# A two-layer graph network on one core: the last scatters wait tile by tile for the stored chunks, and stores are confirmed one tick behind in place of two

## The chip, the cores and the metric

The kernel runs on one core of one Trainium2 chip. The metric is the device time of one execution in microseconds (us), as the median of several. A core has five engines that run side by side, each with its own instruction stream: TensorE (PE; its weight loads are PEld), VectorE (DVE), ScalarE (ACT), GpSimd (POOL) and SyncE (SP). They wait for one another through semaphores. DMAs that SP issues and indirect DMAs (gather or scatter of rows by a column of indices) that POOL issues run beside them.

## What is computed

There are 100,000 nodes with 64 features and 25,000 edges, sorted by destination. Two residual layers follow each other: `x = x + L0(relu(layernorm(x)))`, then `x = x + L1(relu(layernorm(x)))`. Cut to what matters:

```python
dst = jnp.minimum((100000 * jax.random.uniform(key3, (25000,)) ** 2.0).astype(jnp.int32), 99999)
_o = jnp.argsort(dst, stable=True); src = src[_o]; dst = dst[_o]
def layer(h, W, b):                       # L0, twice
    hs = h * inv_out
    msg = hs[src] * mask[:, None]
    agg = (jax.ops.segment_sum(msg, dst, num_segments=N) + hs) * inv_in
    return jax.nn.leaky_relu(agg @ W + b, negative_slope=0.01)
# L1
w = ssp(ssp(bf @ W1 + b1) @ W2 + b2);  m = node_h[src] * (w * edge_h)
s = jax.ops.segment_sum(m, dst, num_segments=n_nodes)
h = s / jnp.maximum(cnt, 1.0)[:, None]
return ssp(ssp(h @ W3 + b3) @ W4 + b4)
```

A node without incoming edges has no sum over edges: its output depends on its own row alone. The destinations are squares of uniform numbers, so the last destination of the first m of the 25,000 sorted edges is near 100000 (m/25000)².

## The kernel before

The work has two parts that run interleaved. The **dense part** computes every node's output as if it had no edges: the 100,000 rows are cut into `NBLK` = 98 chunks of 1024 rows (`BLOCK`), and each chunk passes a pipeline of five ticks over PE, ACT and DVE. The last operation of a chunk is DVE's `p_ot` at L2090. SP then stores the chunk to `out` (`store_out`, L1848), from a ring of three buffers. SP also fetches the rows of a chunk three ticks ahead (`fetch_x`, L1843).

The **edge part** computes the right rows for the nodes that do have edges. The edges are cut into `T` = 196 tiles of 128, with 2 extra tiles (`T2` = 198), and the tiles into `NO` = 25 octets of `J` = 8. Stages B (edge weights), A, C (layer 0) and D (layer 1) each run over the 25 octets; D leaves the finished rows in SBUF as `res`. POOL gathers source rows for them, one tile per indirect DMA (L2402, L2411), and at the end scatters the 198 tiles of `res` over `out` (L2473). Octet 24, the last, has 6 tiles here.

A scatter must come after the store of every chunk that it writes into. Since the edges are sorted, this takes one number per octet: `chunks_due[o]`, the chunk of the octet's last destination plus one (`step_due`, L853 to L859, on DVE in the first phase), and all 98 for the last octet. SP tells how many chunks are stored: `confirm(c)` (L1850) waits until the DMA of chunk c has landed and adds one to `s_stored`. `CONFIRM` = 2 (L1040) sets how far it lags. POOL loads the octet's number into a register (L2469), waits for `s_stored`, adds one to `s_turn` (L2470), and issues the octet's scatters.

The order of dense work among octets is a fixed table, `parts` (L1042 to L1058): each point of the stages runs some thirds of a tick, and SP acts where a tick begins (m % 3 == 0, L1853 to L1863). Point E, after the last octet, runs the ticks that are left (from chunk 60 or so to the end) back to back. Behind it SP stores the last chunk, confirms the rest, and waits for all scatters.

Of the kernel before, what the change touches and what calls it, by code (L numbers as in the profile page):

```python
# [4 lines left out]
ALU = mybir.AluOpType  # L5
# [5 lines left out]
I32 = mybir.dt.int32  # L11
# [3 lines left out]
J = 8  # L15
# [15 lines left out]
def gnn_kernel(nc, x, src, dst, radial, edge_h, gW1, gb1, gW2, gb2,  # L31
# [4 lines left out]
    T = -(-E // P)  # L36
    SLOTS = T * P
    EL = E - (T - 1) * P
    NO = -(-T // J)
    OCT = J * P  # L40
    W = J * D
    NBLK = -(-N // BLOCK)
# [5 lines left out]
    T2 = T + 2  # L48
# [16 lines left out]
    def nt2(o):  # L65

        return min(J, T2 - o * J)
# [21 lines left out]
    def block_rows(t, c):  # L89

        rows = P if c < NBLK - 1 else PL
        return rows, t[c * BLOCK:c * BLOCK + rows * J, :].rearrange("(p j) d -> p (j d)", j=J)
# [5 lines left out]
    with ExitStack() as ctx:  # L98
        def sb(name, shape, dt=F32):
            return ctx.enter_context(nc.sbuf_tensor(name, shape, dt))  # L100
# [29 lines left out]
        rc_slot = sb("rc_slot", [P, T2])  # L130
        root_rows = sb("root_rows", [P, 2, P])
        out_scale2 = sb("out_scale2", [P, NC])
        chunks_due = sb("chunks_due", [1, NO], I32)
        unsorted = sb("unsorted", [1, 1], I32)


# [1 line left out]
        with ExitStack() as ph:  # L138
# [3 lines left out]
            def sem(name):  # L142
                signals.append(nc.alloc_semaphore(name))
                return signals[-1]
# [149 lines left out]
        with ExitStack() as ph:  # L294
# [51 lines left out]
            lo_f = sb("lo_f", [P, 2, T])  # L346
            hi_f = sb("hi_f", [P, 2, T])
            row_f = sb("row_f", [P, 2, T])
            due_f = sb("due_f", [1, NO], I32)
            dst_last = sb("dst_last", [P, T + 1])  # L350
            prev_col = sb("prev_col", [P, 2])
            carr = sb("carr", [P, 2, P])
# [45 lines left out]
            with nc.Block() as block:  # L398
# [358 lines left out]
                def _(dve):  # L757
                    links = [0]

                    def link(ins):  # L760

                        links[0] += 1
                        ins.then_inc(s_link, 1)
                        dve.wait_ge(s_link, links[0])
# [87 lines left out]

                    def step_due():  # L853

                        link(dve.tensor_copy(due_f[:, 0:NO - 1],
                                             dst_last[0:1, 1:(NO - 1) * J + 1].rearrange("o (n j) -> o n j", j=J)[:, :, J - 1]))
                        link(dve.tensor_scalar(due_f[:, 0:NO - 1], due_f[:, 0:NO - 1], 10, None, ALU.logical_shift_right))
                        dve.memset(chunks_due[:, NO - 1:NO], NBLK)
                        dve.tensor_scalar(chunks_due[:, 0:NO - 1], due_f[:, 0:NO - 1], 1, NBLK, ALU.add, ALU.min)  # L859

                    def step_total():

# [95 lines left out]
                    for n in range(T):  # L958
                        dve.wait_ge(s_hist, n + 1)
                        t = n % GROUP  # L960
# [18 lines left out]
                        if n == 8:  # L979
                            step_outs()  # L980
                            step_due()
# [54 lines left out]
        TICKS = NBLK + 4  # L1036
# [1 line left out]
        HIST_LAST = NO + 2  # L1038
        VS, VG, VX, VOUT = 3, 5, 8, 3
        LEAD = VX - 5  # L1040
        CONFIRM = 2
        A_LAST, C_LAST, D_LAST = NO + 2, NO + 1, NO + 3  # L1042
        points = ([("B", k, i) for k in range(HIST_LAST) for i in range(2)] + [("AC", 0, 0)]
                  + [("C", k, i) for k in range(NO - 2) for i in range(4)] + [("CD", 0, 0)]
# [18 lines left out]
        with ExitStack() as ph:  # L1063
# [109 lines left out]
            s_stored, s_turn, s_sc = sem("s2_stored"), sem("s2_turn"), sem("s2_sc")  # L1173
# [36 lines left out]
            def landed(o, ring, each=1):  # L1210

                return 16 * each * (o // ring + 1)
# [17 lines left out]
            with nc.Block() as block:  # L1230
# [608 lines left out]
                def _(sp):  # L1839
                    def fetch_x(c):  # L1840
                        need(sp, S["o"], c - VX + 1)
                        n, v = block_rows(x, c)
                        sp.dma_start(xin[0:n, c % VX], v).then_inc(s_xin[c % VX], 16)  # L1843

                    def store_out(c):
                        sp.wait_ge(S["o"], c + 1)
                        n, v = block_rows(out, c)
                        sp.dma_start(v, ot[0:n, c % VOUT]).then_inc(s_out[c % VOUT], 16)  # L1848

                    def confirm(c):  # L1850
                        sp.wait_ge(s_out[c % VOUT], landed(c, VOUT))
                        sp.sem_inc(s_stored, 1)

                    def dense(point):
                        for m in parts[point]:
                            c = m // 3
                            if m % 3 == 0:
                                if 0 <= c - 5 < NBLK:
                                    store_out(c - 5)
                                if c + LEAD < NBLK:  # L1860
                                    fetch_x(c + LEAD)
                                if 0 <= c - 5 - CONFIRM < NBLK:
                                    confirm(c - 5 - CONFIRM)  # L1863

                    def edges(to, v, signal, o):
                        if o == NO - 1:
# [38 lines left out]
                    for k in range(HIST_LAST):  # L1905
                        if k + 1 < NO:
                            load_radial(k + 1)
                            fetch_rows(k + 1)
                        dense(("B", k, 0))
                        if k < NO:  # L1910
                            store_seg(k)
                        if 0 <= k - 2 < NO:
                            store_w(k - 2)
                        if 1 <= k + 1 < NO:
                            load_edge_h(k + 1)
                        dense(("B", k, 1))
# [33 lines left out]
                    for k in range(A_LAST):  # L1950
# [5 lines left out]
                        if 0 <= k - 2:  # L1956
                            store_hd(k - 2)
                            store_x1(k - 2)
                    dense(("AC", 0, 0))

                    def fetch_self(o):
# [61 lines left out]
                        dense(("D", k, 3))  # L2023
                    dense(("E", 0, 0))
                    for c in range(TICKS - 5, NBLK):
                        store_out(c)
                    for c in range(TICKS - 5 - CONFIRM, NBLK):
                        confirm(c)
                    sp.wait_ge(s_sc, 16 * T2)

# [361 lines left out]
                def _(pool):  # L2392
# [6 lines left out]
                    for o in range(NO):  # L2399
                        for t in range(nt(o)):  # L2400
                            n = o * J + t
# [64 lines left out]

                    for o in range(NO):
                        pool.wait_ge(S["res"], o + 1)
                        pool.wait_ge(s_stored, pool.value_load(chunks_due[:, o:o + 1], min_val=1, max_val=NBLK))  # L2469
                        pool.sem_inc(s_turn, 1)  # L2470
                        for t in range(nt2(o)):
                            n = o * J + t
                            pool.indirect_dma_start(  # L2473
                                out, bass.IndirectOffsetOnAxis(ap=out_u[:, n:n + 1], axis=0),
                                res[:, n, :], None,
                                bounds_check=last_node, oob_is_err=False).then_inc(s_sc, 16)
# [27 lines left out]
```

## Time and profile before

| | us |
|---|---|
| executions timed | 1841.42, 1834.07, 1841.65 |
| their median | 1841.42 |
| the profiled execution's own time | 1835.7 |
| its span in the profile | 1834.1 |
| POOL busy in the span | 1292.3 |
| PE busy in the span | 1414.2 |
| mean granted TensorE clock (share of full speed) | 0.889 |

Busy time is summed by engine over the span, and the engines overlap. A name with a q (POOLq, SPq) is an engine's sequencer: it waits, loads registers and issues, while the engine itself may still be at work on what was issued before. Positions are us from the start of the span.

### The profile page before, as it was taken

The page shows a single profiled execution, that of the slowest core. Times are in us where ns is not written, and L with a number is a line of the kernel's source. Part 1 is how long each engine was busy: PE and PEld are TensorE (multiplying, and loading weights), DVE is VectorE, ACT ScalarE, POOL GpSimd, SP SyncE. Part 2 cuts the span into 40 slices and gives each one's busy share as a digit, 9 for nine tenths or more (in the row PEclk, how much of TensorE's full clock was granted, in tenths as well). Part 3 has the DMA queues.
Part 4 walks back from the last instruction along what each step waited for, and adds up shares of the span by engine and source line. Part 5 has one row for each costly group of instructions (what it writes and reads, how often), then busy time and mean ns, then how long its engine had stood idle before and what let it go on. Part 6 is the DMA issues. An engine that isn't in the chain of part 4 may idle for free.

```text
span 1834.1 us, 28285 instructions
## 1 busy us (share of the span) xinstructions
PE 1414.2 (77%) x9006; PEld 1119.6 (61%) x9006; DVE 1241.9 (68%) x2997; ACT 838.9 (46%) x1931; POOL 1292.3 (70%) x1211
## 2 busy tenths in 40 slices
PE   3799886567666578888877777877788887779993
PEld 1466555456555456767766666756777776657772
DVE  6999872247657856666667656975676666678883
ACT  0233334456465434444433223434565556566662
POOL 6888776578878877777357777727777567777732
PEclk9899986788798789999979889988898889889997
DMA  1222234667576347787756565855355354334431
GB/s 47 56 63 63 61 70 108 190 190 233 146 211 180 99 107 169 176 184 164 173 150 186 160 172 165 236 156 151 94 146 134 93 146 110 86 96 132 133 117 47
DMA packets 446076, 247.55 MB, mean 135 GB/s; under 512 B 363261, under 2 KB 391228, under 8 KB 445780
## 3 DMA queue, kind: packets, MB, share of 16 engines
q1 hardware_dynamic: 408168, 214.47, 42.8%
q0 software_dynamic: 37760, 31.26, 7.2%
q8 instruction: 74, 1.21, 0.3%
q14 instruction: 74, 0.61, 0.1%
HBM read 155.46 MB, written 91.69 MB: 135 GB/s over the span
## 4 chain that ended last, share of the span: by engine, by line
PE 37%; POOL 20%; issue 10%; ACT 7%; DVE 7%; DMA 1%; POOLq 0%; ACTq 0%; DVEq 0%; SPq 0%
POOL p_cio L2402 13%; POOL p_xs L2411 6%; PE bank_e L1399 5%; PE bank_fl L1388 4%; PE bank_e L1262 4%; PE bank_e L1239 3%; PE bank_d L1262 3%; PE bank_d L1277 2%; PE bank_d L1288 2%; PE bank_e L1492 2%; PE bank_e L1536 2%; PE bank_d L1250 2%; PE bank_e L1453 1%; PE bank_e L1424 1%; PE bank_e L1437 1%
## 5 line engine op out<-in xcount | busy, mean ns | idle before, releaser
L2402 POOL DMA_INDIRECT p_cio<-table_c,row_u x196 | 235.3, 1201 | 82.0 <-issue 59.4
L2411 POOL DMA_INDIRECT p_xs<-table_x,p_code_x x196 | 205.4, 1048 | 111.1 <-issue 57.3
L2473 POOL DMA_INDIRECT out_dram<-p_res,out_u x198 | 203.7, 1029 | 110.7 <-issue 61.8
L522 POOL DMA_INDIRECT p_own<-in_x_dram,p_dst_u x198 | 234.9, 1187 | 64.4 <-issue 60.0
L2411 POOL DMA_INDIRECT p_xs<-table_h,p_code_c x196 | 204.2, 1042 | 99.0 <-issue 59.4
L2411 POOL DMA_INDIRECT p_xs<-in_x_dram,src_u x196 | 203.7, 1039 | 59.7 <-issue 59.7
L620 PE MATMUL bank<-p_hot_hi,p_hot_lo 128*128 128x392 f16 x784 | 153.4, 346 | 20.9 <-DVE p_hot_hi L965 20.4
L620 PEld LDWEIGHTS bank<-p_hot_hi,p_hot_lo 128*128 128x128 f16 x784 | 76.9, 101 | 90.0 <-DVE p_hot_hi L965 34.9
L1262 PE MATMUL bank_d<-gW,p_h1T 128*128 128x128 f32 x784 | 113.4, 292 | 2.7 <-DVE p_h L2084 2.6
L1262 PEld LDWEIGHTS bank_d<-gW,p_h1T 128*128 128x128 f32 x784 | 107.2, 208 | 4.8 <-issue 4.1
L1288 PE MATMUL bank_d<-p_hsT,gW 128*128 128x512 f32 x196 | 103.6, 610 | 4.0 <-ACT p_hsT L1616 4.0
L1399 PE MATMUL bank_e<-p_y,p_seg 128*128 128x64 f32 (+1 forms) x784 | 102.7, 289 | 0.0
L1399 PEld LDWEIGHTS bank_e<-p_y,p_seg 128*128 128x128 f32 x784 | 102.2, 210 | 0.2
L2050 DVE TENSOR_REDUCE p_var<-p_sq 128x8 f32<-128x512 f32 x98 | 67.0, 683 | 45.1 <-ACT p_sq L1634 44.2
L2084 DVE SCALAR_TENSOR_TENSOR p_h<-bank_d,p_rel 128x512 f32<-128x512 f32 x98 | 67.3, 687 | 37.4 <-PE bank_d L1303 34.9
L1616 ACT ACTIVATE p_res<-bank_e 128x512 f32<-128x512 f32 (+2 forms) x75 | 44.2, 590 | 99.4 <-PE bank_e L1239 90.4
L1649 ACT ACTIVATE p_rel<-bank_d 128x512 f32<-128x512 f32 x98 | 58.2, 594 | 53.7 <-PE bank_d L1291 52.2
L1388 PE MATMUL bank_fl<-p_seg,p_y 128*128 128x100 f32 x392 | 77.4, 352 | 0.0
L1239 PE MATMUL bank_e<-ident,p_hs 128*128 128x128 f32 x392 | 66.9, 298 | 11.9 <-DVE p_hs L2063 9.2
L1303 PE MATMUL bank_d<-bias,ones 65*128 65x512 bf16 x98 | 40.0, 408 | 46.5 <-ACT p_rel L1654 46.5
L1634 ACT ACTIVATE p_sq<-p_xT 128x512 f32<-128x512 f32 x53 | 33.2, 627 | 81.7 <-DVE p_xT L2074 81.6
L1364 PE MATMUL bank_e<-p_res 128*128 128x198 f16 x196 | 25.6, 283 | 56.3 <-DVE p_res L2176 56.3
(383 smaller groups left out, 3836.0 us busy)
## 6 DMA issues: line engine op xcount, KB each, us to landing
p_seg<-seg_d SPq DMA_DIRECT2D x72, 512.0 KB, 5.3
p_xin<-in_x_dram SPq DMA_DIRECT2D x97, 256.0 KB, 3.0
out_dram<-p_ot SPq DMA_DIRECT2D x97, 256.0 KB, 2.1
p_res<-in_edge_attr_dram SPq DMA_DIRECT2D x24, 512.0 KB
p_res<-dst_rows SPq DMA_DIRECT2D x24, 512.0 KB, 6.4
seg_d<-p_seg SPq DMA_DIRECT2D x24, 512.0 KB, 6.4
table_h<-p_res SPq DMA_DIRECT2D x48, 256.0 KB, 5.8
table_x<-p_res SPq DMA_DIRECT2D x48, 256.0 KB, 2.6
```

The source lines that it names most:

```text
L522: pool.indirect_dma_start(own[:, o % VO, t * D:(t + 1) * D], None, x, bass.IndirectOffsetOnAxis(ap=dst_u[:, n:n + 1], axis=0), bounds_chec ...
L620: last = pe.matmul(bank[b][:, 0:HC], hot_lo[:, n % GROUP, b // 2, (b % 2) * P:(b % 2 + 1) * P], hot_hi[:, n % GROUP, b // 2, :], start=Fal ...
L1239: last = pe.transpose(e0[:, q * P:(q + 1) * P], rows[:, q * P:(q + 1) * P], ident[:])
L1262: pe.matmul(to[:, q * P:(q + 1) * P], rows[:, q * P:(q + 1) * P], w[:], start=(q == 0), stop=False, skip_group_check=True)
L1288: pe.matmul(d2[:], gW1_2[:], hsT[:], start=True, stop=False, skip_group_check=True)
L1388: last = pe.matmul(fl[:, at:at + 4 * (REPEAT // 2)].rearrange("p (r t k) -> p r t k", t=2, k=2), rows(q), seg[:, g % VS, 2 * q:2 * q + 2, ...
L1399: last = pe.matmul(e3[:, t * D:to], seg[:, g % VS, t, :], y[:, o % 2, t // 2, at:at + to - t * D], start=(t == 0), stop=False, skip_group_ ...
L2050: dve.tensor_reduce(var[:], sq[:].rearrange("p (t d) -> p t d", d=D), AX_X, ALU.add).then_inc(S["var"], 1)
L2084: dve.scalar_tensor_tensor(h2[:], d3[:], SLOPE, rel2[:], ALU.mult, ALU.add).then_inc(S["h2"], 1)
L2402: pool.indirect_dma_start(cio[:, n, :], None, table_c, bass.IndirectOffsetOnAxis(ap=row_u[:, n:n + 1], axis=0), bounds_check=last_c, oob_i ...
L2411: pool.indirect_dma_start(xs[:, g % VG, t * D:(t + 1) * D], None, table, bass.IndirectOffsetOnAxis(ap=rows[:, n:n + 1], axis=0), bounds_ch ...
L2473: pool.indirect_dma_start(out, bass.IndirectOffsetOnAxis(ap=out_u[:, n:n + 1], axis=0), res[:, n, :], None, bounds_check=last_node, oob_is ...
```

## The change

POOL's wait is made per tile in octets 23 and 24 (14 tiles) and stays per octet elsewhere; `chunks_due` therefore holds a number per tile. SP confirms a chunk one tick after its store in place of two, and does so ahead of the next store.

```diff
@@ buffers
-        chunks_due = sb("chunks_due", [1, NO], I32)
+        chunks_due = sb("chunks_due", [1, T2], I32)
-            due_f = sb("due_f", [1, NO], I32)
+            due_f = sb("due_f", [1, T - 1], I32)
@@ step_due (DVE, first phase)
-                        link(dve.tensor_copy(due_f[:, 0:NO - 1],
-                                             dst_last[0:1, 1:(NO - 1) * J + 1].rearrange("o (n j) -> o n j", j=J)[:, :, J - 1]))
-                        link(dve.tensor_scalar(due_f[:, 0:NO - 1], due_f[:, 0:NO - 1], 10, None, ALU.logical_shift_right))
-                        dve.memset(chunks_due[:, NO - 1:NO], NBLK)
-                        dve.tensor_scalar(chunks_due[:, 0:NO - 1], due_f[:, 0:NO - 1], 1, NBLK, ALU.add, ALU.min)
+                        link(dve.tensor_copy(due_f[:], dst_last[0:1, 1:T]))
+                        link(dve.tensor_scalar(due_f[:], due_f[:], 10, None, ALU.logical_shift_right))
+                        dve.memset(chunks_due[:, T - 1:T2], NBLK)
+                        dve.tensor_scalar(chunks_due[:, 0:T - 1], due_f[:], 1, NBLK, ALU.add, ALU.min)
@@
-        CONFIRM = 2
+        CONFIRM = 1
@@ dense (SP)
                             if m % 3 == 0:
+                                if 0 <= c - 5 - CONFIRM < NBLK:
+                                    confirm(c - 5 - CONFIRM)
                                 if 0 <= c - 5 < NBLK:
                                     store_out(c - 5)
                                 if c + LEAD < NBLK:
                                     fetch_x(c + LEAD)
-                                if 0 <= c - 5 - CONFIRM < NBLK:
-                                    confirm(c - 5 - CONFIRM)
@@ behind point E (SP)
                     for c in range(TICKS - 5, NBLK):
+                        confirm(c - CONFIRM)
                         store_out(c)
-                    for c in range(TICKS - 5 - CONFIRM, NBLK):
+                    for c in range(NBLK - CONFIRM, NBLK):
                         confirm(c)
@@ scatters (POOL)
                         pool.wait_ge(S["res"], o + 1)
-                        pool.wait_ge(s_stored, pool.value_load(chunks_due[:, o:o + 1], min_val=1, max_val=NBLK))
-                        pool.sem_inc(s_turn, 1)
                         for t in range(nt2(o)):
                             n = o * J + t
+                            if o >= NO - 2 or t == 0:
+                                due = n if o >= NO - 2 else n + J - 1
+                                pool.wait_ge(s_stored, pool.value_load(chunks_due[:, due:due + 1], min_val=1, max_val=NBLK))
+                                pool.sem_inc(s_turn, 1)
                             pool.indirect_dma_start(
```

No DMA changes its place on SP's queue; only the waits between them move. On POOL the program ends, before the change, with octets 23 and 24 as two runs of scatters (8 and 6), each behind one load of `chunks_due` and the two register instructions that go with it (written ISA here):

```order
L2469 TENSOR_LOAD chunks_due
L2469 ISA x2
L2473 DMA out_dram<-p_res,out_u 100000x64 x8
L2469 TENSOR_LOAD chunks_due
L2469 ISA x2
L2473 DMA out_dram<-p_res,out_u 100000x64 x6
L1230 UNCONDITIONAL_BRANCH
```

With the change, POOL comes to the first tiles of octet 23 behind the eight scatters of octet 22:

```order
L2475 DMA out_dram<-p_res,out_u 100000x64 x8
L2473 TENSOR_LOAD chunks_due
L2473 ISA x2
L2475 DMA out_dram<-p_res,out_u 100000x64
L2473 TENSOR_LOAD chunks_due
L2473 ISA x2
L2475 DMA out_dram<-p_res,out_u 100000x64
```

Each of the last 14 scatters now has a load, its register instructions, a wait and a `s_turn` of its own ahead of it: 12 such groups more than before.

## Rows read from the trace of the kernel before

**Rows 1.** The page: busy tenths in 40 slices of the span.
```profile
PE   3799886567666578888877777877788887779993
POOL 6888776578878877777357777727777567777732
```
**Rows 2.** Chain that ended last, from 1809 us: start, length (us), what.
```profile
1810.72 0.70 DVE p_ot L2090
...
1811.44 2.05 DMA out_dram<-p_ot
...
1813.54 0.02 POOLq L2470
...
1814.27 0.98 POOL out_dram L2473
...
1825.85 0.98 POOL out_dram L2473
```
**Rows 3.** Timeline of POOL: octets 21, 22 and 23 start (idle before in brackets).
```profile
1742.95 0.98 POOL L2473 DMA_INDIRECT out_dram<-p_res,out_u  x1 [3.02 <-SPq L1852]
...
1776.08 0.98 POOL L2473 DMA_INDIRECT out_dram<-p_res,out_u  x1 [22.82 <-SPq L1852]
...
1809.12 0.98 POOL L2473 DMA_INDIRECT out_dram<-p_res,out_u  x1 [22.73 <-SPq L1852]
...
1818.13 0.98 POOL L2473 DMA_INDIRECT out_dram<-p_res,out_u  x1 [0.30 <-issue]
1819.41 0.98 POOL L2473 DMA_INDIRECT out_dram<-p_res,out_u  x1 [0.30 <-issue]
```
**Rows 4.** Timeline of SP: stores of chunks 81, 92, 95 and 96.
```profile
1741.26 0.34 SPq L1848 DMA_DIRECT2D out_dram<-p_ot  x1
...
1793.33 0.33 SPq L1848 DMA_DIRECT2D out_dram<-p_ot  x1
...
1805.09 0.33 SPq L1848 DMA_DIRECT2D out_dram<-p_ot  x1
1807.92 0.33 SPq L1848 DMA_DIRECT2D out_dram<-p_ot  x1
```
**Rows 5.** POOL's sequencer at L2469, 1775 to 1782 us (ns; start).
```profile
L2469 POOLq TENSOR_LOAD <-chunks_due x1: 289/289/289, 1779.2 to 1779.2; - x1
L2469 POOLq SEQ_ASSERT  x1: 18/18/18, 1779.7 to 1779.7; - x1
```
**Rows 6.** The same line, whole span (ns min/median/max); L2470, 1775 to 1782 us.
```profile
L2469 POOLq TENSOR_LOAD <-chunks_due x25: 285/291/577, 1507.2 to 1812.2; - x25
...
L2470 POOLq EVENT_SEMAPHORE  x1: 17/17/17, 1775.3 to 1775.3; - x1
```
**Rows 7.** Windows: PE, PEld, DVE, ACT, POOL busy (count), PEclk, DMA share, GB/s.
```profile
1742.00:1753.50 11.50, 11.18 (x80) 8.30 (x80) 9.79 (x22) 7.13 (x16) 8.18 (x8) 1.00 0.46 156
1753.50:1776.00 22.50, 21.98 (x152) 15.84 (x151) 18.50 (x45) 15.64 (x35) 0.00 (x0) 1.00 0.34 109
```
**Rows 8.** The end of the program, L1230: sequencers.
```profile
L1230 POOLq DRAIN  x1: 17388/17388/17388, 1816.5 to 1816.5; - x1
L1230 SPq COMPARE_BRANCH  x1: 38/38/38, 1828.0 to 1828.0; - x1
```
**Rows 9.** Line L1848, whole span; SP's own waits (us, times, longest).
```profile
DMA to landing us min/median/max: 2.0/2.1/6.0
...
SPq L1848 <- DVE p_ot L2090: 456.4, 71, 18.2
```
**Rows 10.** Timeline of SP, two stores that follow each other closely.
```profile
1079.58 0.58 SPq L1848 DMA_DIRECT2D out_dram<-p_ot  x1
...
1082.61 1.42 SPq L1848 DMA_DIRECT2D out_dram<-p_ot  x1
```
**Rows 11.** Timeline of DVE in the first phase; own-row gathers of POOL.
```profile
41.95 0.26 DVE L846 CAST out_u<-p_next_f 128x196 uint32<-128x196 f32 x1
...
43.39 0.20 DVE L859 TENSOR_SCALAR chunks_due<-p_due_f 1x24 int32<-1x24 int32 x1
...
L522 POOL DMA_INDIRECT p_own<-in_x_dram,p_dst_u x198: 992/1042/3418, 17.0 to 311.0; - x198
```

## Prediction

> **What bounds the kernel now.** I read the busy slices first. PE is at 9 of 10 almost to the end of the span, POOL at 7; but in the last slice, the last 46 us, both are low (3 and 2) [rows 1]. A change to the last scatters can only act there, so the chain of waits was read next, from 1809 us [rows 2]. DVE makes the last chunk (its last operation ends at 1811.42), the store is issued at 1811.44 and lands 2.05 us later, and POOL's sequencer passes its last wait at 1813.54. From there on nothing but scatters stands in the chain, a new one every 1.287 us, the last at 1825.85 and 0.98 long, so it ends at 1826.83. The span ends at 1834.1.
>
> The chain hides one thing, and the timeline of POOL shows it [rows 3]. Octet 23, the second to last, starts only at 1809.12, after 22.73 us idle, and POOL then issues 8 + 6 = 14 scatters without a pause: 13 pitches of 1.287 us from 1809.12 give 1825.85. The scatter at 1814.27, the first behind the last wait in the chain, is the fifth of the fourteen, not the first of the last octet. So **the end is set by octet 23's wait plus 14 scatters**, and the final wait at 1813.54 costs nothing: octet 24's first scatter follows octet 23's last at the normal pitch, 1818.13 to 1819.41. Octets 21 and 22 wait in the same way, 3.02 and 22.82 us.
>
> Why octet 23 waits so long follows from the law of the destinations. Tile 191, its last, ends near 100000 (192·128/25000)² = 96.6 thousand, in chunk 94, and with CONFIRM = 2 that chunk is told of only when the store of chunk 96 has been issued, at 1807.92 [rows 4]. The rule can be tried on octet 21: its last tile, 175, ends in chunk 79, so the store of chunk 81, at 1741.26, should free it. It starts at 1742.95. Between stores of chunks 81 and 92 lie 52.07 us, 4.73 us a tick.
>
> **The per-tile wait in octets 23 and 24.** By the same law tiles 184 to 191 end in chunks 87 to 94, tile 192 in 95, 193 in 96 and 194 in 97; 195 to 197 wait for all 98. That is one tile a tick, 1.29 us of POOL's work in every 4.73, so no backlog builds. Chunk 95 is stored at 1805.09 and 96 at 1807.92 [rows 4]; with the landing of 2.05 us [rows 2] and 0.8 us from the sequencer's step to the scatter on the engine (1775.3 to 1776.08 [rows 3, 6]), tile 192 goes at 1807.9 and tile 193 at 1810.8. Both are over by 1811.8. **Four scatters are left for the final wait, in place of ten.** The wait itself ends where it did, 1813.54. The first of the four starts at 1813.54 + 0.78 = 1814.3, the fourth ends at 1814.3 + 3 × 1.287 + 0.98 = 1819.2. Against 1826.83 that is 7.7 us earlier, six pitches.
>
> **The twelve added loads.** Each tile now costs the sequencer a load, a register operation and an assertion: 0.55 us from the load's start (1779.2) to the assertion's end [rows 5]. The issue of a scatter costs it 3.9/8 = 0.49 us (from 1775.3, L2470, to the load at 1779.2 behind eight of them [rows 5, 6]). Together 1.04 us, under the 1.287 that the scatter takes on the engine, so they hide. Of 25 loads the slowest took 577 ns against 291 in the middle [rows 6]; with that one the sum is 1.32 us, 0.04 too long. Ends: nothing, and three restarts of the wait-to-engine path between the last four scatters, 3 × (1.04 + 0.78 − 1.287) = 1.6 us. I take nothing, since the row of the median load is the nearest. The Trainium skill (DMA: Bandwidth & Descriptors, Latency and other measured facts) gives a `tensor_load` a floor of about 600 ns, which speaks against a load per tile: by it a tile would take 1.35 us and the four scatters 0.2 us more, a gain of 7.5. This trace has a median of 291 ns and a maximum of 577, both below that floor, so the rows decide.
>
> **CONFIRM = 1, and the confirmation ahead of the store.** It brings forward the releases before the last: octets 21 and 22 go some 8 us earlier, and tiles 184 to 193 depend on it. With the old lag chunk 95 is told of only behind the issue of the last store, 1811.44 + 0.34, so tiles 192 and 193 would start at 1812.6 and 1813.9 and push the last four to 1815.2: 0.9 us of the 7.7. What it adds: SP now waits for the landing of chunk k before it waits for chunk k+1's result. A store lands after 2.1 us in the middle, 6.0 at most, and in 71 of 98 stores SP stands waiting for DVE anyhow, 456 us in all [rows 9]. In the tail stores come 2.83 us apart at the closest (1805.09 to 1807.92 [rows 4]) and land in 2.05. The closest pair elsewhere that I found is 1079.58 and 1082.61, 3.03 apart [rows 10]. Ends: nothing, and (6.0 − 3.03) = 3.0 us for one such pair, which the ring of three output buffers still covers. I take nothing. If that cover were gone, DVE's `p_ot` would be late next.
>
> **Scatters beside the dense ticks.** Eight of them now run where POOL was idle. PE was busy 11.18 of 11.50 us with scatters beside it and 21.98 of 22.50 without [rows 7]: 97.2% and 97.7%. Nothing.
>
> **step_due.** Three DVE operations grow from 24 to 195 elements. A copy of 196 took 0.26 us where one of 24 takes 0.20 or less [rows 11]: 0.1 us each, 0.3 in all, and the first phase goes by POOL's 198 gathers, which run to 311 us [rows 11]. Nothing; if that cover were gone, 0.3 us.
>
> **What lies behind the last scatter.** 1834.1 − 1826.8 = 7.3 us. SP's wait for the scatters is over at 1828.0, but POOL's DRAIN, begun at 1816.5, lasts 17.39 us, to 1833.9 [rows 8]. I take it as tied to the last scatter's end (7.1 us after it) and so kept whole.
>
> **Sum.** −7.7, with ends −8.0 and −6.1. On the profiled execution: 1835.7 − 7.7 = 1828.0. That execution is 5.7 us below the median of 1841.42, and the four known times (with 1834.07 and 1841.65) are no narrow group; their mean is 1838.2. A new median can lie anywhere in it: from the old median the sum gives 1833.7, from the mean 1830.5. I say 1831.0.
>
> **Rivals.**
> 1. *The loads and waits do not hide.* The last four scatters go at 1.82 us each in place of 1.287. For it: no row shows four single waits in a row. Against: 0.30 us idle at every octet's border where the semaphore was ready, the same as inside. Gain 6.1: 1832.5.
> 2. *The DRAIN is a span of its own.* If its 17.39 us count from its start and not from the last scatter, then it starts behind the last issue, 1813.54 + 3 × 1.04 + 0.49 = 1817.2, 0.7 us later than the 1816.5 of before, and the kernel ends 0.7 us later: the change would buy nothing. Time 1838.9 from the mean. For it: nothing shows what the DRAIN waits for between 1828.0 and 1833.9. Against: such a fixed length would be chance.
> 3. *SP becomes the bound, slower.* In stage C SP is behind; in 27 of 98 stores it did not wait for DVE [rows 9]. If the confirmation holds it there for the rest of a landing, 3.0 us each and on the path, that is 81 us, 1838.2 + 81 − 7.7 = 1911.5. It decides from 17 us in sum (the 7.7 and the 9.2 that count as a change), 0.6 us at each. Against: in those stretches SP comes to its next store many microseconds after the last, with 3.03 as the least found, and a median landing is 2.1.
> 4. *The change does not do what it says*: a tile's number is too high, and octet 23 still comes late. The law of the destinations leaves 0.3 of a chunk for tile 194 only, which changes no tile's place. It would be one or two scatters more behind the last wait, 1.3 to 2.6 us; it is counted with rival 1.
>
> **How the numbers follow.** Forecast 0.80, rivals 1 and 4 together 0.08, rival 2 0.05, rival 3 0.04, and 0.03 for what no row names. About 0.5%, 9.2 us, is what a measurement of this kernel can tell from no change; faster then means under 1832.2. My sum of 7.7 is less than that, but the old median stands at the upper end of its own times. In the forecast case I put 0.58 under 1832.2: 0.46. Rival 1 adds 0.03 and the nameless 0.01: faster 0.50, slower 0.04 (rival 3), same 0.46. The range runs from 1834.07 less 8.0, 1826.0, to 1841.65 less 6.1, 1835.6, and up to 1837.0 to take in part of rival 2; some 0.15 is left out.
>
> **What would show it.** Octet 22 should start near 1768 and tiles 184 to 193 stand apart, about 4.7 us each; four scatters should follow the last `p_ot`'s landing by 0.8 us at a pitch of 1.29, and the last end 7.7 us nearer to the landing than before. The span should end 7.3 us later than the last scatter. More than four scatters behind the landing, a pitch over 1.4, a longer rest behind the last scatter, or stores that SP issues late after `p_ot` would each make the prediction wrong in that step.

## The result and the profile after

| | us |
|---|---|
| before, 7 executions | median 1836.32 (1834.07 to 1841.65) |
| changed, 7 executions | median 1828.32 (1822.60 to 1831.70) |
| ratio, with 95% interval | 0.9943 (0.9923 to 0.9963) |
| profiled execution's span | 1828.7 (before 1834.1) |

The change is faster by 0.57%, 10.5 us with an interval from 6.8 to 14.1. The ratio is that of the means (1837.8 and 1827.3); the medians differ by 8.0. The timeline of SP in the changed kernel gives the issue of the last store:

```profile
1813.74 0.34 SPq L1847 DMA_DIRECT2D out_dram<-p_ot  x1
```

The timeline of POOL gives the scatters; octet 22 begins with the first row, then come tiles 184 and 189, and tiles 192 to 197:

```profile
1770.08 0.98 POOL L2475 DMA_INDIRECT out_dram<-p_res,out_u  x1 [19.26 <-SPq L1851]
...
1780.81 1.45 POOL L2475 DMA_INDIRECT out_dram<-p_res,out_u  x1 [0.30 <-issue]
...
1798.47 0.98 POOL L2475 DMA_INDIRECT out_dram<-p_res,out_u  x1 [3.75 <-SPq L1851]
...
1810.23 0.98 POOL L2475 DMA_INDIRECT out_dram<-p_res,out_u  x1 [2.72 <-SPq L1851]
1813.08 1.48 POOL L2475 DMA_INDIRECT out_dram<-p_res,out_u  x1 [1.87 <-SPq L1851]
1816.63 0.98 POOL L2475 DMA_INDIRECT out_dram<-p_res,out_u  x1 [2.07 <-SPq L1851]
1817.92 0.98 POOL L2475 DMA_INDIRECT out_dram<-p_res,out_u  x1 [0.30 <-issue]
1819.20 0.98 POOL L2475 DMA_INDIRECT out_dram<-p_res,out_u  x1 [0.30 <-issue]
1820.49 0.98 POOL L2475 DMA_INDIRECT out_dram<-p_res,out_u  x1 [0.30 <-issue]
```

Two executions differ by more than the change: here the dense part ended later, the last store at 1813.74 against 1811.44 [rows 2]. So the end is read from that store, which takes the drift out. Call the stretch from the issue of the last store to the end of the last scatter **the tail**. Before it was 1826.83 − 1811.44 = 15.39 us [rows 2]; now it is 1820.49 + 0.98 − 1813.74 = 7.73, which is 7.66 less. With 2.3 us of drift in the other direction it gives the 5.4 by which the spans differ. Four scatters start behind the final wait where ten did, at an unchanged pitch of 1.287.

What follows the last scatter did not change. The line of the program's end:

```profile
L1229 POOLq DRAIN  x1: 8740/8740/8740, 1819.8 to 1819.8; - x1
```

The DRAIN is 8.74 us long and not 17.39 [rows 8], and ends 7.02 us behind the last scatter as before. From that scatter to the end of the span 7.26 us are left, again as before (7.26).

The cost of the loads and waits, from the changed kernel's line L2473 (whole span) and SP's own waits:

```profile
L2473 POOLq TENSOR_LOAD <-chunks_due x37: 283/288/560, 1506.6 to 1818.6; - x37
```
```profile
SPq L1847 <- DVE p_ot L2090: 403.2, 70, 17.8
SPq L1851 <- DMA out_dram<-p_ot: 60.2, 46, 1.8
```

There are 37 loads where there were 25. SP now waits 60.2 us for landings, at most 1.8 at a time, and 53 us less for `p_ot` (456.4 in [rows 9]): most of the new wait is taken out of an old one.

### The profile page after: what moved, and what is told of

Same layout as the page of the kernel before. It is cut to its first block, busy times and chain, and to the rows that moved or that the text cites. A ratio compares the mean times of both kernels' runs of the same rounds, so it can differ in the third digit from the quotient of the medians.

```text
span 1828.7 us, 28333 instructions
## 1 busy us (share of the span) xinstructions
PE 1413.2 (77%) x9006; PEld 1119.8 (61%) x9006; DVE 1242.7 (68%) x2997; ACT 839.4 (46%) x1931; POOL 1295.6 (71%) x1211
## 3 DMA queue, kind: packets, MB, share of 16 engines
q8 instruction: 74, 1.21, 0.3%
## 4 chain that ended last, share of the span: by engine, by line
PE 37%; POOL 19%; issue 10%; DVE 7%; ACT 7%; DMA 1%; POOLq 0%; ACTq 0%; DVEq 0%; SPq 0%
POOL p_cio L2402 13%; POOL p_xs L2411 6%; PE bank_e L1398 5%; PE bank_fl L1387 4%; PE bank_e L1261 4%; PE bank_e L1238 3%; PE bank_d L1261 3%; PE bank_d L1276 2%; PE bank_d L1287 2%; PE bank_e L1535 2%; PE bank_e L1491 2%; PE bank_d L1249 2%; PE bank_e L1452 1%; PE bank_e L1423 1%; PE bank_e L1436 1%
```

## Experiments

The tail is read in each one's own profile, so it is free of drift. The ratios of e1 to e4 are to the same 27 executions of the kernel before (median 1835.76). In each of e2 to e9 the edit is to the changed kernel. e5 to e9 were timed once each (1824.71, 1820.88, 1831.35, 1820.61 and 1823.10), which says nothing of them in a spread of over 10 us; they are read from their profiles alone.

### e1: the changed kernel again

No edit.

> The changed kernel once more, to size the gain and its spread. Theory A (the gain is six scatters behind the last landing and nothing else): 7.7 us, ratio 0.9958; from the issue of the last store to the end of the last scatter 7.7 us again. Theory B (the earlier confirmation also moves something earlier in the kernel): the ratio stays near 0.994, 10 us or more, while this stretch is the same 7.7 us; the dense part or the D stage then ends sooner in its profile than in that of before.

Measured: tail 7.74 us; median 1826.74 of 10 executions, ratio 0.9953 (0.9932 to 0.9974), 8.6 us. With the first seven it makes 17 executions against 34 of before, and their means differ by 9.1 us, give or take 2.3. The 7.7 of theory A lies inside that, and so does the 10 of theory B, so the times do not choose between them. The dense part gives B no support: its last store is at 1808.73 here, 1813.74 in the first profile and 1811.44 before, so it moves to both sides.

### e2: per-tile waits alone

```diff
-        CONFIRM = 1
+        CONFIRM = 2
@@ dense (SP), and the same behind point E
-                                if 0 <= c - 5 - CONFIRM < NBLK:
-                                    confirm(c - 5 - CONFIRM)
                                 if 0 <= c - 5 < NBLK:
                                     store_out(c - 5)
                                 if c + LEAD < NBLK:
                                     fetch_x(c + LEAD)
+                                if 0 <= c - 5 - CONFIRM < NBLK:
+                                    confirm(c - 5 - CONFIRM)
```

> Per-tile waits with the old lag (CONFIRM = 2, confirmation behind the store). Theory A: chunk 95 is told of only behind the issue of the last store, so tiles 192 and 193 run into the final wait: tile 192 starts 1.2 us behind that issue, six scatters follow one another, and the stretch from the last store's issue to the end of the last scatter is 1.2 + 5 x 1.287 + 0.98 = 8.6 us (before 15.4, changed 7.7): gain 6.8 us. Theory B: it loses what the earlier confirmation gave earlier in the kernel, 3 us or more on top, ratio near 0.998.

The timelines of SP (last store) and of POOL (tiles 191 to 193, and the last):

```profile
1816.32 0.34 SPq L1847 DMA_DIRECT2D out_dram<-p_ot  x1
```
```profile
1814.00 0.98 POOL L2474 DMA_INDIRECT out_dram<-p_res,out_u  x1 [1.85 <-SPq L1851]
1817.53 0.98 POOL L2474 DMA_INDIRECT out_dram<-p_res,out_u  x1 [2.55 <-SPq L1851]
1818.82 0.98 POOL L2474 DMA_INDIRECT out_dram<-p_res,out_u  x1 [0.30 <-issue]
...
1823.96 0.98 POOL L2474 DMA_INDIRECT out_dram<-p_res,out_u  x1 [0.30 <-issue]
```

Tile 192 starts 1.21 us behind the store's issue, six scatters follow one another, tail 8.62 (expected 8.6). Median 1828.02 of 6, ratio 0.9950 (0.9932 to 0.9968). B's ratio of 0.998 lies outside: without the earlier confirmation nearly all of the gain is still there.

### e3: the earlier confirmation alone

```diff
-                            if o >= NO - 2 or t == 0:
-                                due = n if o >= NO - 2 else n + J - 1
+                            if t == 0:
+                                due = min(n + J - 1, T2 - 1)
```

> CONFIRM = 1 ahead of the store, with one wait per octet everywhere. Theory A: octet 23 starts when chunk 94 has landed, some 7 us ahead of the last store's issue, and is just over when the last store has landed; six scatters then follow: the stretch from the last store's issue to the last scatter's end is 3.1 + 5 x 1.287 + 0.98 = 10.5 us, gain 4.9 us. The two halves alone would give 6.8 + 4.9 = 11.7, more than both together, because both take the same scatters out of the end. Theory B: most of the measured gain is here, 8 us or more.

SP's last store, then POOL: octet 23 starts, and the last scatter:

```profile
1813.90 0.34 SPq L1847 DMA_DIRECT2D out_dram<-p_ot  x1
```
```profile
1806.67 0.98 POOL L2475 DMA_INDIRECT out_dram<-p_res,out_u  x1 [26.01 <-SPq L1851]
...
1823.40 0.98 POOL L2475 DMA_INDIRECT out_dram<-p_res,out_u  x1 [0.30 <-issue]
```

Octet 23 starts 7.2 us ahead of that issue and its 14 scatters run without a pause: tail 10.48 (expected 10.5). Median 1830.36 of 12, ratio 0.9964 (0.9950 to 0.9978), 6.6 us; the 4.9 of A is inside, the 8 of B is inside too. The tails size the halves: 15.39 − 8.62 = 6.8 for tiles alone, 15.39 − 10.48 = 4.9 for the confirmation alone, 7.7 for both. They overlap by 4.0 us, as A says: both take the same scatters out of the end. A tail says nothing of what happens ahead of it, so against B stands e2, not e3.

### e4: one scatter out of the tail

```diff
-                        for t in range(nt2(o)):
+                        for t in ([nt(o)] + list(range(nt(o))) + [nt(o) + 1] if o == NO - 1 else range(J)):
                             n = o * J + t
                             if o >= NO - 2 or t == 0:
-                                due = n if o >= NO - 2 else n + J - 1
+                                due = (P - 1 if n == T else n) if o >= NO - 2 else n + J - 1
```

> Changed kernel, with the scatter of tile 196 (rows of nodes whose edges begin tiles 0 to 127, so none beyond chunk 42) put first in octet 24, waiting for the number of tile 127. Theory A: three scatters in place of four behind the final wait, the stretch from the last store's issue to the last scatter's end is 7.73 - 1.29 = 6.4 us, 1.3 us faster than the changed kernel. If the four scatters are held by something else than their count, the stretch stays at 7.7.

```profile
1812.25 0.34 SPq L1847 DMA_DIRECT2D out_dram<-p_ot  x1
```
```profile
1806.33 0.98 POOL L2475 DMA_INDIRECT out_dram<-p_res,out_u  x1 [0.30 <-issue]
...
1815.15 0.98 POOL L2475 DMA_INDIRECT out_dram<-p_res,out_u  x1 [2.07 <-SPq L1851]
1816.43 0.98 POOL L2475 DMA_INDIRECT out_dram<-p_res,out_u  x1 [0.30 <-issue]
1817.72 0.98 POOL L2475 DMA_INDIRECT out_dram<-p_res,out_u  x1 [0.30 <-issue]
```

The first line is SP's last store, the others are POOL's tiles 196, 194, 195 and 197. Tile 196 goes at 1806.33 in a gap that was idle, and three are left: tail 6.46, a pitch less. Median 1827.07 of 12, ratio 0.9950 (0.9935 to 0.9965). Its interval clears 1, so it beats the kernel before; from the changed kernel no timing can tell it, only the tail does (1.27 us).

### e5: the confirmation behind the store, still one tick late

The edit is e2's in SP's order, with CONFIRM left at 1.

> Changed kernel with CONFIRM = 1, but the confirmation of a chunk stands behind the next chunk's store and fetch, as before the change. Theory A: tile 193 then starts 1.2 us behind the issue of the last store in place of 0.7 ahead of it, and is over just as the final wait ends: the stretch to the last scatter's end stays 7.7 us, so the place of the confirmation buys nothing, only the count does. Rival: tile 193 is late enough to push the four, 8.0 us or more.

Tail 7.73 in one profile. The last store is issued at 1808.12, and tiles 193 and 194 follow:

```profile
1809.33 0.98 POOL L2474 DMA_INDIRECT out_dram<-p_res,out_u  x1 [2.54 <-SPq L1851]
1811.00 0.98 POOL L2474 DMA_INDIRECT out_dram<-p_res,out_u  x1 [0.69 <-issue]
```

Tile 193 starts 1.21 us behind the store's issue. It ends at 1810.31, 0.1 us after the store has landed, but 0.69 us before tile 194 can start, so it holds nothing up. Moving the confirmation ahead of the store buys nothing in the tail; the lag of one does.

### e6: two loads per tile

```diff
+                                if o >= NO - 2:
+                                    pool.value_load(chunks_due[:, due:due + 1], min_val=1, max_val=NBLK)
                                 pool.wait_ge(s_stored, pool.value_load(chunks_due[:, due:due + 1], min_val=1, max_val=NBLK))
```

> A second load of chunks_due with its register instructions ahead of each of the last 14 scatters. Theory (a load hides while the sequencer's 1.0 to 1.1 us per tile is under the 1.287 of a scatter): with two the sequencer needs 1.12 + 0.55 = 1.67 us and becomes the bound: the last three pitches grow from 1.287 to about 1.67, the stretch from 7.7 to 8.9 us. Rival (loads run beside everything): pitch 1.287, 7.7 us.

```profile
1806.01 0.98 POOL L2477 DMA_INDIRECT out_dram<-p_res,out_u  x1 [3.68 <-SPq L1851]
1807.69 0.98 POOL L2477 DMA_INDIRECT out_dram<-p_res,out_u  x1 [0.69 <-issue]
1809.36 0.98 POOL L2477 DMA_INDIRECT out_dram<-p_res,out_u  x1 [0.69 <-issue]
1811.03 0.98 POOL L2477 DMA_INDIRECT out_dram<-p_res,out_u  x1 [0.68 <-issue]
```

This is POOL's timeline, the last four scatters. The pitch is 1.67 us, the idle time ahead of each 0.69 in place of 0.30, the tail 8.89 (expected 8.9). A load costs nothing until the sequencer's work per tile passes the 1.287 of a scatter, and then all that is above it.

### e7: per-tile waits in all octets

```diff
-                            if o >= NO - 2 or t == 0:
-                                due = n if o >= NO - 2 else n + J - 1
+                            if True:
+                                due = n
```

> Per-tile waits in all 25 octets. Theory (one load per tile hides): while scatters follow one another in octets 0 to 16 the pitch stays 1.29 us, the end is as in the changed kernel, 7.7 us from the last store's issue. Rival (a floor of some 0.6 us per load shows in a long row of them): a pitch of 1.35 or more.

198 loads instead of 37. The tail is 7.71. From the first scatter to the hundredth it is 132.2 us, as in the changed kernel. The mean pitch is 1.335 with and without the loads; it is over 1.287 because some scatters take up to 1.5 us in place of 0.98. So the loads add nothing.

### e8 and e9: what the DRAIN is

e8 adds a wait behind the last scatter:

```diff
                                 bounds_check=last_node, oob_is_err=False).then_inc(s_sc, 16)
+                    pool.wait_ge(s_sc, 16 * T2)
```

> Changed kernel; POOL waits for the landing of all scatters before its program, and so its DRAIN, ends. Before and after the change the DRAIN ends 7.07 us after the last scatter's end on the engine. If that is work that follows a scatter by itself, the DRAIN now begins some 1.2 us after the scatter and still ends at 7.1 us: no change in the 7.26 us from the last scatter to the end of the span. If the DRAIN has a length of its own from where POOL goes idle, the rest grows by about 1.2 us; if it is short once everything has landed, the rest shrinks to some 2 us.

```profile
1809.46 0.98 POOL L2475 DMA_INDIRECT out_dram<-p_res,out_u  x1 [0.30 <-issue]
```
```profile
L1229 POOLq DRAIN  x1: 7012/7012/7012, 1811.8 to 1811.8; - x1
```

The last scatter ends at 1810.44, the DRAIN begins 1.3 us later, and takes 7.0 us from there. The rest of the span grows from 7.26 to 8.57.

e9 leaves the last 14 scatters out:

```diff
+                            if o >= NO - 2:
+                                continue
                             pool.indirect_dma_start(
@@
-                    sp.wait_ge(s_sc, 16 * T2)
+                    sp.wait_ge(s_sc, 16 * (NO - 2) * J)
```

> Left out: the 14 scatters of octets 23 and 24 (POOL still loads and waits for them, SP waits for the 184 others), so the rows of the last 14 tiles keep the values of the dense part. POOL's last scatter is then over some 30 us before the last store lands and the DRAIN begins. If the 7.0 us of the DRAIN are what is left of work behind a scatter, it is short here (0.04 us, as the second DRAIN at the border of the phases) and the span ends about 1 us behind the last landing. If they are the length of a DRAIN that follows any scatter since the DRAIN before it, it lasts 7.0 us again, and the span ends 7.5 us behind the landing: the floor under this tail.

```profile
L1229 POOLq DRAIN  x1: 5866/5866/5866, 1815.4 to 1815.4; - x1
```

The last scatter is over at 1778.07, 37 us before the DRAIN begins, and the DRAIN still takes 5.87 us. It is neither the 0.04 nor the 7.0 that I expected. The span ends 8.1 us behind the last landing (1811.30 + 2.05); 2.0 of them pass before the DRAIN begins, while POOL's sequencer still goes through the loads of the last three tiles.

## Why the prediction was right in its mechanism and off in its level

- **What bounds the end.** Right. It was 14 scatters behind octet 23's wait. In e3 they still run as 14 but start 7.2 us ahead of the last store's issue in place of 2.3 (1811.44 − 1809.12): the start is 4.9 us earlier, and so is the end.
- **Per-tile waits.** Right. Tiles 192 and 193 were told to go with the landings of chunks 95 and 96, and did; four are left, the first 2.9 us behind the last store's issue (0.05 + 2.05 + 0.78), the tail 7.66 shorter against 7.7 predicted. That tiles 184 to 193 would stand 4.7 us apart is right for some only: 184 and 185 still follow octet 22 without a wait, and from there on they come 2.8 to 4.8 us apart. It costs nothing, since all of them are over before the final wait ends.
- **The added loads.** Hidden, as taken. The sequencer's cost per tile was put at 1.04 us. In the changed kernel its loads start at 1816.41 and 1817.52, so it is 1.11; under 1.287 still, but nearer. e6 took the cover away and found the price. The floor of about 600 ns for a `tensor_load` that the Trainium skill gives (DMA: Bandwidth & Descriptors, Latency and other measured facts) does not hold here: the 198 loads of e7 took 283 to 567 ns.
- **CONFIRM = 1.** Its 0.9 us beside the per-tile waits: 8.62 − 7.73 = 0.89 in e2. That the confirmation stands ahead of the store does nothing (e5), which the prediction did not see. That octet 21 would start 8 us earlier was wrong: it had waited only 3.02 us [rows 3] and POOL was busy with octet 20 till then. Octet 22 did: 8.3 us earlier against the dense part.
- **SP, the dense ticks, step_due.** A stop at a landing was at most 1.8 us in this profile (2.9 in e7), and 53 of the 60.2 us came out of waits for `p_ot`; of the 81 us of rival 3 no run shows anything. No row shows a cost of the other two.
- **The DRAIN.** Kept whole, as taken, and rival 2's fixed length from its start is out: in the nine profiles in which it begins before the last scatter's end (before, changed, e1 to e7) it lasts from 8.2 to 17.4 us and ends 7.02 us behind that scatter each time. Begun later, it is not tied to the scatter's end (e8, e9).
- **The level: here the forecast failed.** The sum of 7.7 was right, its starting point was not. "From the mean 1830.5. I say 1831.0" put the old kernel at 1838.7 (1831.0 + 7.7), from four executions. Seven gave a median of 1836.32, 27 more gave 1835.76, and the mean of all 34 is 1836.5: the level was 2.2 to 2.4 us too high, over a quarter of the effect. Against the measured median of 1836.32, 1831.0 is a gain of 5.3 us only, where 8.0 was measured between the medians and 10.5 between the means. From 1836.32 the sum gives 1828.6, against 1828.32 measured; that it comes so close is partly luck, since the means of the same executions differ by 2.5 us more than the medians. The lower end of −8.0 has no term behind it in the working.
- **The bar for "faster".** It was put at 9.2 us, and the 0.50 for faster came from 7.7 being less, weighed against a guess on where the new median would fall in a spread of 7.6 us. The measured 0.57% is over that bar, but its interval holds 7.7 us (0.42%) as well: that it came out above is luck. The bar was also too high for these runs. e3's gain of 6.6 us stands clear of no change (0.9950 to 0.9978).

What stays open is whether any of the gain lies outside the tail: 9.1 us between the pooled means, give or take 2.3, against 7.7. The granted clock on record with each execution narrows it. In the 27 executions of the kernel before and in the 17 of the changed one, a higher clock goes with a shorter time, by some 5 us for each 0.01 (correlations −0.56 and −0.65). The means are 0.8899 before and 0.8936 changed. Some 0.0016 of that step follow from the shorter tail itself, for in it PE is idle and the clock is at the lower of its two levels (1.2 GHz, 0.50). A window of the kernel before, columns as in [rows 7]:

```profile
1819.00:1824.00 5.00, 0.00 (x0) 0.00 (x0) 0.00 (x0) 0.00 (x0) 3.78 (x5) 0.50 0.07 25
```

The rest of the step is worth about 1 us of the 8.8 between the means of these two sets. At an equal clock up to the last store the two kernels then differ by 7.7 us, give or take 1.7: an estimate, by a straight line through both sets, in which the 10 of theory B no longer lies. Why the clock was higher in those executions is not shown.

## What to carry to other kernels

Where a chain of waits ends in a row of like instructions, go back on their engine to where the row began without a pause: what releases its first member sets the end, not the wait that the chain names. A wait made finer is worth the number of instructions that it takes out from behind the last event, and two changes that take out the same ones do not add. Measure an end effect from the last event ahead of it in each trace, not between spans: here the spans of one kernel drift by more than the effect.

## What the runs showed of the hardware

- POOL's DRAIN at the end of the program ends 7.02 us behind the end of the last scatter (nine profiles). It takes 7.01 from its own start when that is 1.3 us behind one (e8), and 5.87 even 37 us behind one (e9). The DRAIN that ends the first phase, in the kernel before, is this:

```profile
L398 POOLq DRAIN  x1: 23988/23988/23988, 296.4 to 296.4; - x1
```

It begins while gathers still run and ends 8.4 us behind the last gather, in this and in all ten other profiles. Two more follow 12 and 13 us behind its end and take 0.16 and 0.04. What these lengths are made of isn't shown.

- From POOL's sequencer passing a wait to the scatter on the engine it is 0.78 us. While scatters queue on the engine the sequencer runs ahead: one register load with its checks per scatter leaves the pitch at 1.287 us, two make it 1.67 (e6).
